# Cross attention on one core: the stationary operand of transposes and value projections gets one column more

## The edit

In the cross stages each of the three transposes of a tile of probabilities, and each stationary operand of a value projection, takes 126 columns in place of 125: the first column of the next part, or the spare one, comes along. PSUM gets one row more, which nobody reads. The moving operands are as before. The table of durations gives a transpose event .33 in place of .37. Ahead of the first projection 34 dummy transposes of 128 columns become 4, and 49 short dummy transposes and matmuls of several forms follow; 9 of them read a rounded copy of the identity, which GpSimd writes once.

```diff
-            return .48 if st.self_ else .37
+            return .48 if st.self_ else .33
...
+            def turn_parts():
+
+                for cols in (64, 96, 125, 126):
+                    for _ in range(3):
+                        nc.tensor.transpose(pO[0:cols, 0:T], ident[0:T, 0:cols], ident[0:T, 0:T])
+                for cols in (64, 96, 125, 126):
+                    for _ in range(3):
+                        mm(pO[0:cols, 0:64], ident[0:T, 0:cols], ident[0:T, 0:64], True, True)
+                words = hid_lo_t[:, 7, 0:128]
+                pe.wait_ge(ident_rounded, 1)
+                for cols in (64, 126, 128):
+                    for _ in range(3):
+                        mm(pO[0:cols, 0:64], words[:, 0:cols], words[:, 0:64], True, True)
+                for cols in (64, 126):
+                    for _ in range(4):
+                        for r in range(2):
+                            rows = slice(64 * r, 64 * r + 64)
+                            nc.tensor.transpose(pS[r][0:cols, 0:64], ident[rows, 0:cols], ident[rows, 64 * r:64 * r + 64])
...
-                    turn_nothing(pO, 34)
+                    turn_nothing(pO, 4)
+                    turn_parts()
...
-                            c = src_half[rows, n % 2, KM:2 * KM] if m else src[rows, n % 2, 2 * SP:2 * SP + KM]
-                            ins = mm(g_bank(f._replace(m=m))[0:KM, :], c, w_view(slot, 1, col + ks + o * 512, 512)[rows], False, True)
+                            c = src_half[rows, n % 2, KM:2 * KM + 1] if m else src[rows, n % 2, 2 * SP:2 * SP + KM + 1]
+                            ins = mm(g_bank(f._replace(m=m))[0:KM + 1, :], c, w_view(slot, 1, col + ks + o * 512, 512)[rows], False, True)
...
-                        c = [src[:, n % 2, i * SP + e.m * KM:i * SP + (e.m + 1) * KM] for i in range(3)]
+                        c = [src[:, n % 2, i * SP + e.m * KM:i * SP + (e.m + 1) * KM + 1] for i in range(3)]
...
-                            mm(g[0:sh.krows, :], l, r, i == 0, False)
+                            mm(g[0:KM + 1, :], l, r, i == 0, False)
                     else:
-                        accumulate(g[0:sh.krows, 0:cols], passes).then_inc(pieces, 1)
+                        accumulate(g[0:T if st.self_ else KM + 1, 0:cols], passes).then_inc(pieces, 1)
...
+                    n = T if STAGES[s].self_ else KM + 1
                     for i in range(sh.G * sh.KT):
-                        lhsT = probs(U)[0][:, i * sh.krows:(i + 1) * sh.krows]
-                        ins = nc.tensor.transpose(g[0:sh.krows, i * T:(i + 1) * T], lhsT, ident[0:T, 0:T])
+                        lhsT = probs(U)[0][:, i * sh.krows:i * sh.krows + n]
+                        ins = nc.tensor.transpose(g[0:n, i * T:(i + 1) * T], lhsT, ident[0:T, 0:T])
...
             pool.wait_ge(ident0, 4)
+            pool.wait_ge(const_ready, 1)
+            pool.tensor_copy(hid_lo_t[:, 7, 0:128], ident[:, :]).then_inc(ident_rounded, 1)
```

More of the change, by code:

```diff
@@ L1037, in program @@
         ao_biased, ao_rounded, ao_split = sem("ao_biased"), sem("ao_rounded"), sem("ao_split")
+        ident_rounded = sem("ident_rounded")
         ao5_out, ao5_biased = sem("ao5_out"), sem("ao5_biased")
```

## The program it belongs to

```python
q = (xq @ Wq).reshape(B, N, HEADS, D_HEAD)
k = (xc @ Wk).reshape(B, S, HEADS, D_HEAD)      # S = 375 in a cross stage
v = (xc @ Wv).reshape(B, S, HEADS, D_HEAD)
scores = jnp.einsum('bnhd,bshd->bhns', q, k) * scale
attn = jax.nn.softmax(scores, axis=-1)
out = jnp.einsum('bhns,bshd->bnhd', attn, v).reshape(B, N, HEADS * D_HEAD)
return out @ Wo + bo
```

## The kernel as it stood

| | before |
|---|---|
| median of 3 runs | 1540.73 us (1540.02 to 1542.3) |
| the profiled execution's own time | 1542.28 us |
| its span | 1540.3 us |
| TensorE matmul (PE) busy | 1497.8 us, 97% |
| TensorE weight load (PEld) busy | 1303.2 us, 85% |
| ScalarE (ACT) busy | 1019.6 us, 66% |
| VectorE (DVE) busy | 909.3 us, 59% |
| GpSimd (POOL) busy | 845.4 us, 55% |
| mean granted TensorE clock | 0.999 |

### One profiled run, no edit

How to read it: one execution, slowest core, us unless ns; L and a number is a source line. 1 busy time by engine, 2 the same in 40 slices (tenths; PEclk the granted TensorE clock), 3 DMA queues, 4 the chain that set the end, 5 groups by cost and what they waited for, 6 DMA issues and landing times.

```text
span 1540.3 us, 37329 instructions
## 1 busy us (share of the span) xinstructions
PE 1497.8 (97%) x13798; PEld 1303.2 (85%) x13798; DVE 909.3 (59%) x2450; ACT 1019.6 (66%) x2958; POOL 845.4 (55%) x1400
## 2 busy tenths in 40 slices
PE   8999999999999999999999999999999998899998
PEld 7888888888889898888888888988888887778878
DVE  7566544455557655654455556654445558867774
ACT  6666667667662655767666773466666669888871
POOL 3666357676553544546666745256666755844431
PEclk9999999999999999999999999999999999999999
DMA  6223110001111200210100111110000121011000
GB/s 206 77 92 122 59 32 19 19 19 46 44 46 32 87 1 9 76 50 19 30 25 19 44 60 45 43 56 19 26 30 19 37 72 35 18 34 34 19 1 25
DMA packets 41619, 67.27 MB, mean 44 GB/s; under 512 B 8352, under 2 KB 16352, under 8 KB 41440
## 3 DMA queue, kind: packets, MB, share of 16 engines
q1 hardware_dynamic: 40848, 64.71, 13.2%
q10 hardware_dynamic: 592, 0.17, 0.1%
HBM read 59.33 MB, written 5.54 MB: 42 GB/s over the span
## 4 chain that ended last, share of the span: by engine, by line
PE 84%; DVE 5%; ACT 4%; POOL 3%; issue 3%; DMA 0%; SPq 0%; DVEq 0%; ACTq 0%; POOLq 0%
PE pG L1369 49%; PE pO L1369 12%; PE pG L1569 12%; PE pS L1369 10%; ACT P L1757 1%; DVE KF L1911 1%; DVE W L1841 1%; DVE nmax L1893 1%; POOL W L2049 1%; PE pG L1630 1%; DVE full L1976 0%; POOL hT_lo L2129 0%; POOL hT_hi L2127 0%; ACT QF_hi L1701 0%; POOL P L2038 0%
## 5 line engine op out<-in xcount | busy, mean ns | idle before, releaser
L2038 POOL TENSOR_SCALAR P<-P,rinv 112x375 f32<-112x375 f32 (+1 forms) x640 | 329.3, 527 | 241.0 <-DVE rinv L1917 240.5
L1757 ACT ACTIVATE P<-pS,nmax 112x375 f32<-112x375 f32 (+1 forms) x640 | 308.5, 497 | 102.6 <-DVE nmax L1893 102.5
L1369 PE MATMUL pG<-hT_hi,W 128*128 128x224 f32 (+2 forms) x1312 | 297.0, 305 | 4.6 <-POOL hT_lo L2129 2.0
L1770 ACT ACTIVATE PT<-pG 125x336 f32<-125x336 f32 (+1 forms) x448 | 198.6, 469 | 79.8 <-PE pG L1569 78.9
L1369 PEld LDWEIGHTS pG<-hT_hi,W 128*128 128x128 f32 x1312 | 221.3, 191 | 18.5 <-issue 3.0
L1569 PE MATMUL pG<-ident,P 112*125 112x112 f32 (+1 forms) x1472 | 225.4, 278 | 8.5 <-POOL P L2038 2.7
L1893 DVE TENSOR_REDUCE nmax<-pS 112x1 f32<-112x375 f32 (+1 forms) x448 | 227.5, 549 | 6.9 <-PE pS L1369 5.3
L1569 PEld LDWEIGHTS pG<-ident,P 112*125 112x125 f32 (+1 forms) x1472 | 186.0, 176 | 40.8 <-ACT PT L1770 4.5
L1369 PE MATMUL pG<-src,W 128*128 128x376 f32 (+1 forms) x956 | 220.0, 353 | 0.3 <-ACT whole_f L1705 0.2
L1369 PE MATMUL pG<-hT_lo,W 128*128 128x224 f32 (+2 forms) x656 | 194.2, 296 | 0.0
L1369 PEld LDWEIGHTS pG<-src,W 128*128 128x128 f32 (+1 forms) x956 | 158.3, 188 | 27.7 <-issue 25.2
(11 more groups left out here) (146 smaller groups left out, 2844.2 us busy)
## 6 DMA issues: line engine op xcount, KB each, us to landing
wraw<-wts SPq DMA_DIRECT2D x110, 256.0 KB, 2.5
src<-ctx_split SPq DMA_DIRECT2D x64, 282.0 KB, 3.0
ctx_split<-hid_lo_t SPq DMA_DIRECT2D x8, 564.0 KB, 3.8
whole_f<-wts SPq DMA_DIRECT2D x14, 256.0 KB, 5.9
V<-ctxT SPq DMA_DIRECT2D x8, 376.0 KB, 4.2
src_half<-ctx_split SPq DMA_DIRECT2D x21, 94.0 KB, 3.2
bo_b<-bo SPq DMA_DIRECT2D x10, 128.0 KB, 3.3
wraw<-wts SPq DMA_DIRECT2D x8, 64.0 KB
```

The lines of the kernel that those rows point to most:

```text
L1369: return nc.tensor.matmul(o, l, r, start=first, stop=last)
L1757: ins = act.activation(o, pS[U % 4][0:T, i * n:(i + 1) * n], ACT.Exp, bias=nmax[:, r, i:i + 1], accum_out=rsum[:, r, i:i + 1])
L1770: act.activation(o[0:sh.krows, 0:n], g[0:sh.krows, 0:n], ACT.Copy).then_inc(pt_ready, 1)
L2038: ins = pool.tensor_scalar(o, o, rinv[:, r, i:i + 1], st.nscale, ALU.mult, ALU.mult)
```

## A guess before measuring

TensorE was taken to set the end, with 84% of the chain of waits. Of a 40 us ceiling from shorter transpose steps, 55% or 22 us was counted, value projections giving nothing: 1519 us predicted, range 1504 to 1537 us.

## On the chip

New time over old: 0.9929, so faster.

The kernel took 1531.05 us (median of 4 runs, 1529.37 to 1531.36) against 1541.2 us of the kernel before beside it: a ratio of 0.9929 with a 95% interval of [0.9917, 0.9941], 10.15 us less. The prediction had the direction; its 22 us were more than twice the effect.

A forecast was written before the change was run, and what follows sets the result against it.

The forecast's parts named there:

- The main cause: Transposes of probabilities on TensorE: 126 columns, being even, load in about 142 ns instead of 188, shortening each step; 22 us gained.
- The rival named ahead: Transposes of probabilities: parity not the cause, load stays 188 ns, opening and worse order cost 4 us: 1545 us; slower: 0.07.
- the fear for the middle one of the three parts: Transposes of probabilities: the middle part starts on an odd word and might stay slow, leaving two thirds of the gain.
- The step: Time from one transpose of probabilities to the next in a run on TensorE: to fall from 121 to about 95 ns.
- the ceiling: Most the transposes of probabilities could save: 1536 of them x 26 ns = 40 us.
- The discount: Transposes: 55% of 40 us counts, 22 us, as groups of three expose part of each step and waits for ScalarE, GpSimd appear.
- The value projections: Weight loads of the value projections: in proportion to width, 186 ns at 125 columns and 191 at 128, so no gain.
- The opening: Dummies ahead of the first projection: 30 long ones swapped for 49 short ones, within 1 us either way.
- The order: Order of events under the changed table of durations: some may be reordered, for a few us.

## Review

### Why the prediction was half right

**The main cause, right.** The kernel became 10.15 us faster because the transposes of the probabilities follow each other faster: their step was set by a weight load that is slow at an odd number of columns. With 126 columns in the transposes and nothing else changed the kernel took 1529.15 us against 1542.01 us; the load fell from 188 to 140 ns and the median step from 109 to 96 ns. With 127 and 125 columns the loads were back at 189 ns and the time at 1544.01 us. The rival named ahead, that 126 columns load as slowly as 125, fell. So did the fear for the middle one of the three parts, which starts on an odd word: the median loads of the parts are 139, 140 and 139 ns.

**The step, mis-sized.** This is what failed. The prediction took the step from a run of twelve 125-column transposes, (1.52 - 0.188) / 11 = 121 ns, and expected 95 ns after: 26 ns each, 40 us for 1536. The 95 ns were right (96 measured). But the 121 ns were not the step of the load. In that run the tenth transpose waits for ScalarE to empty a PSUM bank: ten of the eleven steps between its loads are 106 to 110 ns, and the one onto the tenth is 251 ns, which alone lifts the mean from 108 to 121 ns. That wait does not shrink with the load. With ScalarE's copies cut to a third the same run advances by 108 ns before the change and 94 after. The true saving is 13 to 14 ns, so the ceiling is 1536 x 13.5 = 21 us, not 40. With the instructions of TensorE in the traces of before and after paired one by one, the steps that start at a transpose did give 19.9 us (1489 of the 1536, those without idle time).

**The discount, right in size by luck, wrong in half its reason.** 55% was to be left because only part of a step would be exposed (not hidden behind other work) in the usual groups of three, and because shorter TensorE work would run into waits. The first did not happen: in the paired traces the two steps inside a run of three fell by 12.5 ns each on average, and the median step from the last transpose of any run to the work behind it from 42 to 28 ns, so the whole saving was exposed. The second did, and by itself took 38%: of 19.9 us some 12.4 were left once other steps were counted. One taker is ScalarE's copy out of PSUM. In the 30 runs of twelve TensorE now reaches the tenth transpose early, and the step onto it grew by 2.7 us in all; with two thirds of that copy left out it did not grow, and the change was worth 13.5 us instead of 10.15. By the medians these two amounts are not clear of each other's noise; the profiled spans, less the clock, put the difference at some 2.2 us. The other takers were not isolated. A ceiling twice too high made the forecast twice too large: 55% of 21 us would have been 11.5 us.

**The value projections, right.** Their loads went from 186 to 187 ns, and the whole change without its transposes took 1543.27 us, a ratio of 1.0006 [0.9997, 1.0015] to before.

**The opening, about right.** It was to be within 1 us either way. The first projection starts 1.9 us later, and about half of that is taken up by two waits that were there already; by the paired traces of the whole change and of the transposes alone 0.7 us stay. The times do not resolve it.

**The order, next to no effect.** A few us were allowed for it. The changed table of durations leaves the order of events on TensorE and GpSimd as it was and moves 19 of 1880 places on ScalarE and 17 of 1849 on VectorE. In the whole change without its transposes TensorE's starts shift by 0.2 us against before from 60 us to the end, the value projections included.

### What to carry to other kernels

Before a step is read off a run of equal instructions, look whether the run is all one thing. A wait in its middle for a buffer that another engine empties goes into the average and will not shrink with the instruction: here one step of 251 ns among eleven. A wait at its start does the same on the matmul rows, where the first step of such a run is 197 ns. Check the step against a second run, entered from other work; here the matmuls of a run of six gave 106 ns where the loads of the run of twelve gave 121. When f32 stationary data of a transpose has an odd number of columns and a spare column lies beside it, loading that column as well is worth a try.

### What the runs showed of the hardware

The load of f32 stationary data for a transpose took 133 ns at 112 columns, 140 at 126, 141 at 128, and 188 to 189 at 125 and 127. So one column more took 48 ns off, and one more again put 49 back. With an even number the load no longer seems to set the pace: the median step is 96 ns at 126 columns and at 112 in the changed kernel, with the same 112 moving columns, though the loads differ by 7 ns. The projections' loads show no such jump at 125, 126 and 128 columns (186, 187 and 191 ns).

The dummies ahead of the changed kernel's first projection load the same columns of the identity once for transposes (line 1430) and once for plain f32 matmuls (line 1370):

```profile
L1370 PEld LDWEIGHTS pO<-ident 112*126 112x126 f32 x6 | 0.7, 190 | 0.0
L1370 PEld LDWEIGHTS pO<-ident 112*125 112x125 f32 x6 | 0.7, 189 | 0.0
...
L1430 PEld LDWEIGHTS pO<-ident 112*125 112x125 f32 x3 | 0.4, 189 | 0.0
L1430 PEld LDWEIGHTS pO<-ident 112*126 112x126 f32 x3 | 0.3, 144 | 0.0
...
L1430 PEld LDWEIGHTS pO<-ident 112*64 112x64 f32 x3 | 0.3, 111 | 0.0
L1430 PEld LDWEIGHTS pO<-ident 112*96 112x96 f32 x3 | 0.3, 126 | 0.0
```

So it is not that an odd number slows a load below the usual: at 125 columns the load of a transpose takes the 189 ns of a plain f32 matmul, and it is the even numbers that are faster, 144 against 190 ns at 126. The plain matmuls at 125 columns advance by 109 ns with 64 moving columns, as the odd transposes do with 112, so that step is the load's. Why an odd number loses the faster load is not shown.

The Trainium skill, in "TensorE: Matmul & The Clock Gate", section "Weight-path perf modes — Fast Weight Load (FWL) and DoubleRow", ties the compiler's fast weight load to 128 weights and an input type other than FP32. The loads here are f32 in the rows and differ by a quarter at 126 columns against 125 and 127; no run here shows which mode they ran in.
